# A transformer stack of attention, feed-forward, attention, feed-forward: the instruction order of the first attention, of GpSimd in the feed-forwards and of the row-maxima transfer is changed

## The diff under test

In the first attention the order of the programs of TensorE, ScalarE and VectorE changes within a block: the scores of the second sequence come ahead of the key projection, those of the next block's first sequence ahead of the transposes of the block after it; the maxima and their negation are two calls, with other work between them; the rotations of the keys follow the negation. What belongs to the hand-over (the layer norm of the first feed-forward block, the count of weight low parts and its flag) moves from the last block to the one before it, and TensorE does two transposes and one output projection ahead of its branch. On GpSimd in both feed-forwards the low part of gate chunk 2 (counted from 0) is computed behind that of gelu chunk 3. In the second attention the negation of the maxima stays where it was, and the DMA of the rows is issued behind the next exponential.

```diff
             def pe_body(pe, b, before, one, two):
+                pe_scores(pe, b, 1)
                 if one:
                     pe_proj(pe, n1, "k")
-                pe_scores(pe, b, 1)
+                for h in (1, 0):
+                    pe_probT(pe, b, 0, h)
                 if one:
                     pe_proj(pe, n1, "kr")
-                for h in range(HA):
-                    pe_probT(pe, b, 0, h)
-                if before:
-                    pe_out(pe, b.after(-1))
                 pe_pv(pe, b, 0)
                 if one:
                     pe_proj(pe, n1, "v")
+                if before:
+                    pe_out(pe, b.after(-1))
+                if one:
+                    pe_scores(pe, n1, 0)
                 if two:
                     pe_T(pe, n2)
-                if one:
-                    pe_scores(pe, n1, 0)
-                for h in (1, 0):
+                else:
+                    pe.wait_ge(s_tu, 2 * BLOCKS)
+                    nxt["pe_T"](pe, FIRST_BLOCK)
+                for h in (0, 1):
                     pe_probT(pe, b, 1, h)
                 if two:
+                    pe_proj(pe, n2, "qr")
                     pe_proj(pe, n2, "q")
-                    pe_proj(pe, n2, "qr")
+                else:
+                    pe.wait_ge(s_vr, BLOCKS)
+                    ffn["pe_total"](pe)
                 pe_pv(pe, b, 1)
...
             def dve_body(dve, b, before, one, two):
                 dve_inverse(dve, b, 0)
                 if two:
                     norm.dve_stats(dve, n2)
+                else:
+                    nxt["norm"].dve_stats(dve, FIRST_BLOCK)
                 dve_normalise(dve, b, 0)
+                dve_max(dve, b, 1)
+                if two:
+                    norm.dve_shift(dve, n2)
+                dve_negate(dve, b, 1)
                 if one:
                     dve_rope(dve, n1, "k")
-                dve_max(dve, b, 1)
-                if one:
                     dve_rope(dve, n1, "kr")
-                if two:
-                    norm.dve_shift(dve, n2)
-                if before:
-                    dve_update(dve, b.after(-1))
                 dve_inverse(dve, b, 1)
+                if not two:
+                    norm.dve_free(dve)
+                    nxt["norm"].dve_apply(dve, FIRST_BLOCK, True)
                 if one:
                     dve_v(dve, n1)
                 dve_normalise(dve, b, 1)
+                if before:
+                    dve_update(dve, b.after(-1))
                 if one:
                     dve_max(dve, n1, 0)
+                    dve_negate(dve, n1, 0)
                 if two and not is_block(b, 0):
                     ffn["beside"]["dve"](dve, n2)
                 if two:
+                    dve_rope(dve, n2, "qr")
                     dve_rope(dve, n2, "q")
-                    dve_rope(dve, n2, "qr")
+                else:
+                    ffn["dve_flag"](dve)
+                    nxt["dve_xlo"](dve, FIRST_BLOCK)
...
             def act_body(act, b, before, one, two):
+                act_normalise(act, b, 0)
                 if before:
                     act_out(act, b.after(-1))
-                act_normalise(act, b, 0)
-                for h in range(HA):
+                for h in (1, 0):
                     act_probT(act, b, 0, h)
...
             def pe_program(pe):
                 pe_scores(pe, LAST_BLOCK, 1)
-                pe.wait_ge(s_vr, BLOCKS)
-                ffn["pe_total"](pe)
+                for h in (1, 0):
+                    pe_probT(pe, LAST_BLOCK, 0, h)
+                pe_out(pe, LAST_BLOCK.after(-1))
...
+            GATES_BEHIND = ((0,), (1,), (), (2, 3))
             def pool_body(pool, b, before, one, two):
                 for c in range(KC):
                     pool_glo(pool, b, False, c)
-                    if one:
-                        pool_hlo(pool, b.after(1), c)
+                    for gate in GATES_BEHIND[c]:
+                        if one:
+                            pool_hlo(pool, b.after(1), gate)
...
                 nc.scalar.activation(nmT[half][:, :], misc[0:2 * GROUPS, :], ACT.Copy, scale=-1.0).then_inc(s_nm, 1)
+
+            def act_max_rows(act, m, half):
                 act.wait_ge(s_nm, HALVES * m.t + half + 1)
                 act.wait_ge(s_p1, STEPS * m.t + HALF * (half + 1))
                 act.dma_start(qs[m.odd][3 * DB::QUART, 2 * half:2 * half + 2, :].bitcast(F32), nmT[half][:, :].bitcast(F32))
...
                 for n in range(STEPS):
-                    for p in range(PAIRS):
-                        act_exp(act, b, n, p)
+                    act_exp(act, b, n, 0)
+                    if n == MAX1_AT + 1:
+                        act_max_rows(act, b, 1)
+                    if one and n == MAX0_AT + 1:
+                        act_max_rows(act, n1, 0)
+                    act_exp(act, b, n, 1)
```

More of the change, by code:

```diff
@@ L419, in pe_proj @@
                 elif which == "qr":
+                    pe.wait_ge(s_xT, t + 1)
                     project(misc[0], wA[:, WQR, :], xT).then_inc(s_qr, 1)
@@ L473, in pe_body @@
                 n1, n2 = b.after(1), b.after(2)
+                nxt = link["next"]
+                pe_scores(pe, b, 1)
                 if one:
                     pe_proj(pe, n1, "k")
-                pe_scores(pe, b, 1)
+                for h in (1, 0):
+                    pe_probT(pe, b, 0, h)
                 if one:
                     pe_proj(pe, n1, "kr")
-                for h in range(HA):
-                    pe_probT(pe, b, 0, h)
-                if before:
-                    pe_out(pe, b.after(-1))
                 pe_pv(pe, b, 0)
@@ L510, in pe_program @@
                 pe_scores(pe, LAST_BLOCK, 1)
-                pe.wait_ge(s_vr, BLOCKS)
-                ffn["pe_total"](pe)
+                for h in (1, 0):
+                    pe_probT(pe, LAST_BLOCK, 0, h)
+                pe_out(pe, LAST_BLOCK.after(-1))
             def pe_last(pe, parts):
                 nxt = link["next"]
-                pe_out(pe, LAST_BLOCK.after(-1))
-                for h in range(HA):
-                    pe_probT(pe, LAST_BLOCK, 0, h)
-                pe.wait_ge(s_tu, 2 * BLOCKS)
-                nxt["pe_T"](pe, FIRST_BLOCK)
                 pe_pv(pe, LAST_BLOCK, 0)
@@ L524, in pe_last @@
                 nxt["pe_gate"](pe, FIRST_BLOCK, 0, parts)
-                for h in (1, 0):
+                pe.wait_ge(s_ex, UNITS * BLOCKS)
+                nxt["pe_gate"](pe, FIRST_BLOCK, 1, parts)
+                for h in (0, 1):
                     pe_probT(pe, LAST_BLOCK, 1, h)
                 nxt["pe_T"](pe, SECOND_BLOCK)
-                pe.wait_ge(s_ex, UNITS * BLOCKS)
-                nxt["pe_gate"](pe, FIRST_BLOCK, 1, parts)
+                nxt["pe_gate"](pe, FIRST_BLOCK, 2, parts)
                 pe_pv(pe, LAST_BLOCK, 1)
-                for c in range(2, KC):
-                    nxt["pe_gate"](pe, FIRST_BLOCK, c, parts)
+                nxt["pe_gate"](pe, FIRST_BLOCK, 3, parts)
             def pe_tail(pe, at, c):
@@ L586, in act_body @@
                     act_xT(act, n2)
-                for h in (1, 0):
+                else:
+                    nxt["act_xhi"](act, FIRST_BLOCK)
+                for h in (0, 1):
                     act_probT(act, b, 1, h)
@@ L603, in act_program @@
                 nxt = link["next"]
+                act_normalise(act, LAST_BLOCK, 0)
                 act_out(act, LAST_BLOCK.after(-1))
-                act_normalise(act, LAST_BLOCK, 0)
-                for h in range(HA):
+                for h in (1, 0):
                     act_probT(act, LAST_BLOCK, 0, h)
                 act_exp(act, LAST_BLOCK, 1)
-                nxt["act_xhi"](act, FIRST_BLOCK)
                 act_normalise(act, LAST_BLOCK, 1)
                 nxt["act_tanh"](act, FIRST_BLOCK, 0)
-                for h in (1, 0):
+                for h in (0, 1):
                     act_probT(act, LAST_BLOCK, 1, h)
@@ L646, in dve_max, with dve_negate @@
                                      AX.X).then_inc(s_mx, 1)
+            def dve_negate(dve, b, s):
                 dve.wait_ge(s_mx, SEQS * b.t + s + 1)
@@ L716, in dve_program @@
                 dve_max(dve, b0, 0)
+                dve_negate(dve, b0, 0)
                 dve_rope(dve, b1, "q")
@@ L724, in dve_program @@
                 dve_inverse(dve, LAST_BLOCK, 0)
-                nxt["norm"].dve_stats(dve, b0)
                 dve_normalise(dve, LAST_BLOCK, 0)
-                ffn["dve_flag"](dve)
                 dve_max(dve, LAST_BLOCK, 1)
-                norm.dve_free(dve)
-                nxt["norm"].dve_apply(dve, b0, True)
+                dve_negate(dve, LAST_BLOCK, 1)
+                nxt["norm"].dve_stats(dve, b1)
                 dve_update(dve, LAST_BLOCK.after(-1))
                 dve_inverse(dve, LAST_BLOCK, 1)
-                nxt["dve_xlo"](dve, b0)
-                nxt["norm"].dve_stats(dve, b1)
                 dve_normalise(dve, LAST_BLOCK, 1)
```

(6 more changed lines are left out.)

## What the kernel has to compute

```python
x = x + attn_a(layernorm(x))   # x: (16, 256, 128), 2 heads of 64, half of each head rotated by position
x = x + ffn(layernorm(x))
x = x + attn_b(layernorm(x))   # 16 heads of 8, causal mask
x = x + ffn(layernorm(x))

# attn_a, attn_b: q, k, v projections; softmax(q @ k.T * scale) @ v; output projection and bias
def ffn(x):                    # ternary weights (-1, 0, 1), hidden width 512, a scale for each output
    h = silu(lin(x, w1)) * lin(x, w2)
    h = gelu(lin(h, h1))
    h = gelu(lin(h, h2))
    return lin(h, w3)
```

## The kernel as it stood

| what | value |
|---|---|
| median of 3 runs | 766.37 us |
| the profiled execution | 768.21 us, its span 766.4 us |
| busy, TensorE (PE) | 685.7 us, 89% |
| busy, VectorE (DVE) | 484.8 us, 63% |
| busy, ScalarE (ACT) | 454.9 us, 59% |
| busy, GpSimd (POOL) | 431.0 us, 56% |
| chain that ended last: PE, DVE, POOL, issue, ACT, DMA | 48%, 13%, 13%, 12%, 8%, 5% |
| idle time of PE ended by POOL's gelu low parts (L1129) | 15.1 us |

### Profiler output for the unedited kernel

The page is one execution under the profiler, slowest core; times in us unless marked ns, Lnnn a source line. Parts: engine busy times, 40 slices in busy tenths (PEclk is TensorE's granted clock), DMA queues, the critical chain, the costliest instruction groups (busy, mean ns, idle before and its releaser), DMA issues.

```text
span 766.4 us, 13977 instructions
## 1 busy us (share of the span) xinstructions
PE 685.7 (89%) x4706; PEld 472.0 (62%) x4706; DVE 484.8 (63%) x957; ACT 454.9 (59%) x801; POOL 431.0 (56%) x444
## 2 busy tenths in 40 slices
PE   3789896799999999999999999999878899999996
PEld 1455555477787777665555555555445777777784
DVE  6668885567555586456767767766658356675510
ACT  2677774555665565445656566666665555556663
POOL 4455441377867776433444544543555677777763
PEclk9999998899999999999999999999999999999998
DMA  6110320000000003531645654645111000000000
GB/s 182 39 38 20 62 27 2 0 1 1 0 1 0 0 0 99 177 111 43 209 147 177 239 169 156 229 140 180 57 63 41 16 15 15 14 0 15 15 15 27
DMA packets 33028, 52.47 MB, mean 68 GB/s; under 512 B 4560, under 2 KB 9680, under 8 KB 32976
## 3 DMA queue, kind: packets, MB, share of 16 engines
q1 hardware_dynamic: 32784, 51.53, 21.3%
q10 hardware_dynamic: 192, 0.26, 0.1%
HBM read 27.15 MB, written 24.38 MB: 67 GB/s over the span
## 4 chain that ended last, share of the span: by engine, by line
PE 48%; DVE 13%; POOL 13%; issue 12%; ACT 8%; DMA 5%; ACTq 1%; POOLq 1%; DVEq 0%; SPq 0%
PE banks L220 44%; POOL f_h_lo L1122 5%; POOL f_g_lo L1129 5%; ACT b_prob L1448 2%; DMA b_o_dram<-b_o 2%; DVE xn L182 2%; DVE a_mx L645 2%; PE banks L212 2%; ACT a_prob L548 1%; DMA b_den<-b_o_dram 1%; DVE a_prob L657 1%; DVE f_hidden L1072 1%; DVE a_straight L630 1%; PE banks L957 1%; DVE f_gate L1068 1%
## 5 line engine op out<-in xcount | busy, mean ns | idle before, releaser
L1129 POOL TENSOR_TENSOR f_g_lo<-f_gelu,f_g_hi 128x512 fp32r<-128x512 f32 x128 | 167.9, 1316 | 68.8 <-ACT f_g_hi L1024 68.5
L1023 ACT ACTIVATE f_gelu<-banks,cols 128x512 f32<-128x512 f32 x128 | 88.2, 689 | 141.9 <-PE banks L220 139.3
L220 PE MATMUL banks<-f_g_hi,whi 128*128 128x512 f32 x320 | 132.7, 415 | 15.1 <-POOL f_g_lo L1129 15.1
L1534 DVE TENSOR_REDUCE b_segment_max<-banks 128x6 f32<-128x768 f32 x128 | 116.2, 949 | 45.0 <-PE banks L220 44.6
L1644 POOL TENSOR_SCALAR_AFFINE_SELECT b_prob<-b_prob 128x512 f32<-128x512 f32 x128 | 81.7, 641 | 111.6 <-ACT b_prob L1448 111.4
L1448 ACT ACTIVATE b_prob<-banks 128x768 f32<-128x768 f32 x128 | 102.6, 809 | 63.4 <-PE banks L220 55.0
L220 PE MATMUL banks<-f_g_lo,whi 128*128 128x512 f32 x320 | 128.1, 400 | 0.0
L1122 POOL TENSOR_TENSOR f_h_lo<-f_hidden,f_h_hi 128x512 fp32r<-128x512 f32 x60 | 77.5, 1292 | 58.7 <-DVE f_h_hi L1075 58.7
L220 PE MATMUL banks<-f_h_hi,whi 128*128 128x512 f32 x256 | 104.4, 408 | 3.2 <-POOL f_h_lo L1122 2.7
L220 PE MATMUL banks<-f_h_lo,whi 128*128 128x512 f32 x256 | 102.1, 399 | 0.0
L1024 ACT ACTIVATE f_g_hi<-banks,cols 128x512 fp32r<-128x512 f32 x128 | 87.1, 680 | 0.0
(11 more groups left out here) (124 smaller groups left out, 1052.1 us busy)
## 6 DMA issues: line engine op xcount, KB each, us to landing
f_h_hi<-b_q_dram SPq DMA_DIRECT2D x16, 512.0 KB, 4.0
f_h_lo<-b_k_dram SPq DMA_DIRECT2D x16, 512.0 KB, 5.0
b_o_dram<-b_o SPq DMA_DIRECT2D x8, 1024.0 KB, 4.3
b_q_dram<-b_q_hi SPq DMA_DIRECT2D x16, 256.0 KB, 3.2
b_k_dram<-b_k_hi SPq DMA_DIRECT2D x16, 256.0 KB, 3.3
w_stage<-in_wF SPq DMA_DIRECT2D x8, 352.0 KB, 3.2
b_q_dram<-b_q_lo SPq DMA_DIRECT2D x8, 256.0 KB, 3.4
b_k_dram<-b_k_lo SPq DMA_DIRECT2D x8, 256.0 KB, 3.8
```

The costliest lines, as they stand in the source:

```text
L220: return nc.tensor.matmul(out, lhsT, rhs, start=start, stop=stop)
L1023: nc.scalar.activation(gf[c % 2][:, :], z_bank[c % 2], ACT.Gelu, scale=scale).then_inc(s_gf, 1)
L1129: nc.gpsimd.tensor_tensor(lo[:, c, :], gf[c % 2][:, :], hi[:, c, :].bitcast(F32), ALU.subtract).then_inc(s_glo[c % 2], 1)
L1534: nc.vector.reduce_max(seg[:, g, s, 2 * p:2 * p + 2, :], first_pass[:, 2 * p:2 * p + 2, 0:3 * P].rearrange("p b (c k) -> p b c k", c=3), A ...
```

## Timing with the edit

New time over old: 0.9783, so faster.

The changed kernel takes 750.04 us (median of 4 runs, 748.6 to 750.28) against 766.43 us of the kernel before, timed beside it: a ratio of 0.9783, with a 95% interval of 0.9766 to 0.98, or 16.4 us less. The profiled execution took 750.22 us, its span is 748.3 us.

A forecast was written before the change was run, and what follows sets the result against it. Each of the four stages was taken to have its own bound, with TensorE busy 48.45 of 50 us in a feed-forward. Savings of 10 + 5 + 4 + 3 = 22 us gave 744 us, range 734 to 757 us.

The forecast's parts named there:

- GpSimd's order in the feed-forwards: Both feed-forwards: gate chunk 2's low part moved behind lets TensorE start second hidden product up to 1.28 us sooner; 10 us.
- The second attention: Second attention: 0.56 us of issuing the maxima leave the path to the next exponential, twice a block; 3 us off.
- The inner order of the first attention: First attention: transposes and normalisation leave the next block's score chain; 0.7 us in each of 7 blocks, 5 us off.
- The hand-over: First attention to first feed-forward: layer norm and flag come a block sooner, the branch itself stays; 4 us off.
- The rival: First attention: key rotations and VectorE's earlier work lengthen the score loop 2.5 us in 7 blocks, 784 us; slower: chance 0.04.

## Afterwards

### Why the prediction was right, and which of its terms were off

The forecast was 744 us with a range of 734 to 757; the kernel took 750.04 us. The direction and the places were right; no size of the four parts was. The main cause of the 16.4 us: waits on the path of TensorE were taken out or shortened in three places, and each place gives its share alone. With only the first attention and its hand-over changed the kernel is 9.0 us faster by the medians (ratio 0.9876), with only the DMA of the row maxima issued behind the next exponential 5.8 us (0.9937, which is 4.8 us), with only GpSimd's order changed 4.5 us (0.9939). The largest single piece is the earlier hand-over from the first attention to the first feed-forward, 6.7 us. The three ratios multiply to 0.9754, which would be 18.9 us less; together they give 16.4 us. The 2.5 us between are within what the single intervals leave open.

- **GpSimd's order in the feed-forwards: counted with 10 us, measured 4.5. This is the term that was mis-sized.** The mechanism was right: GpSimd was the chain in front of the second hidden product, and with the low part of a gate chunk out of it TensorE is busy 49.94 of 50 us instead of 48.45. A steady block shrinks from 22.55 to 21.78 us, by 0.8 us. But the forecast counted 0.7 us in each of 14 blocks and 1.28 us in the first of each stage (by these figures even 11 us, not 10). Only four steady blocks in each stage show it: 90.2 us for four before, 87.1 us with this part alone, in both feed-forwards, and one more block of the second gives 0.9 us. The first blocks gave nothing in the first feed-forward (52.4 us from its first tanh to its first update of x, against 51.3) and 0.5 us in the second. In the first feed-forward the seventh block gives 1.1 us back (25.7 us instead of 24.6): TensorE waits 2.3 us instead of 0.5 for the layer norm of the second attention's first block, since it arrives earlier and the layer norm itself took 4.0 us instead of 3.0. The longest wait for a gelu low part, 2.9 us in the last block, stays, since there no gate chunk stood in front. In all, TensorE's waits for gelu low parts fell from 15.1 to 4.3 us with this part alone, 10.8 us, and the kernel gained 4.5: in part other waits took their place (1.8 us more for the layer norm above, and 1.2 us more, from 2.1 to 3.3, for the second attention's transposed outputs on GpSimd); the rest isn't accounted for.
- **The second attention: counted with 3 us, measured 4.8 by the ratio and 5.8 by the medians.** TensorE's 7.1 us of waits for exponentials between 350 and 500 us fell to 0.7, and a steady block is 1.35 us shorter. The forecast took a third of the wait; in the steady blocks nearly all of it went. The measured figure mixes executions with different clocks: of ten, the three with a mean granted clock of 0.968 took 767.0 to 768.3 us, about what the kernel before took, and the other seven, at 0.974 to 0.982, took 757.6 to 763.3.
- **The inner order of the first attention: counted with 5 us, measured 2.3.** The round of a steady block fell from 14.0 us to 13.2 (maxima at 59.2, 73.2, 87.2 us before; 56.7, 69.9, 83.0, 96.4 us after), as forecast. At the sixth such mark the changed kernel is 5.7 us ahead (109.3 against 115.0), but at the stage's last maxima only 2.9 (122.4 against 125.3). With the inner order alone it was 3.5 us there, 4.3 us at the first tanh and 1.7 at the first update of the feed-forward. So some of the gain is lost in the stage's last blocks, and some behind the old hand-over; the cause of either loss stays open.
- **The hand-over: counted with 4 us, measured 6.7** (765.24 us with the inner order alone, 758.54 us with the hand-over as well). The pause at TensorE's branch stays, 3.2 us instead of 5.1. With two transposes and a projection put back behind the branch the kernel took 747.94 us, a ratio of 0.9734 against the changed kernel's 0.9783, so the gain isn't in what was put ahead of it. What is left is that the layer norm, the flag and the first gate products come sooner; these were not separated, and the clock has a share: from 120 to 170 us its mean is 0.86 with the inner order alone and 0.90 with the hand-over as well.

The first attention and its hand-over together were forecast with 9 us and gave 9.0, by two errors that cancel: that is luck. The rival, a score loop longer by 2.5 us a block because VectorE does more ahead of the maximum, didn't come: the loop became shorter, although VectorE is now at 28.00 of 30 us.

The clock took part of what was left, and the forecast had no term for it. This window of the kernel after, in the second attention, is from the profiled execution:

```profile
513.00:514.00 1.00, 0.44 (x4) 0.33 (x4) 0.94 (x2) 0.38 (x2) 0.63 (x1) 1.00 0.00 0
514.00:515.00 1.00, 0.43 (x2) 0.13 (x2) 1.00 (x2) 0.50 (x1) 0.34 (x1) 0.86 0.15 33
515.00:516.00 1.00, 0.91 (x3) 0.13 (x2) 0.28 (x1) 0.00 (x0) 0.30 (x1) 0.50 0.00 0
...
523.00:524.00 1.00, 1.00 (x16) 0.65 (x16) 0.69 (x1) 0.27 (x1) 0.00 (x0) 0.50 0.06 16
524.00:525.00 1.00, 1.00 (x16) 0.34 (x8) 1.00 (x2) 0.54 (x1) 0.30 (x1) 0.52 0.00 0
525.00:526.00 1.00, 1.00 (x13) 0.63 (x10) 0.13 (x1) 0.33 (x1) 1.00 (x2) 1.00 0.00 0
```

VectorE had waited 2.0 us for the DMA of the softmax denominators, until 513.06 us, and the maxima that TensorE needed came late. TensorE was less than half busy for 2 us; then its granted clock fell from 1.00 (2.4 GHz) to 0.50 (1.2 GHz) for about 10 us, though it was fully busy nearly all of that time. The Trainium skill says in "TensorE: Matmul & The Clock Gate", section "What's actually happening", that "the default state is throttled, and activity releases the throttle"; this trace agrees, the clock coming back at 525 us after stretches of full activity. What it cost is seen beside the like block of two kernels whose clock stayed up: the kernel before, and the changed kernel with one layer norm moved in the first feed-forward (748.65 us). In this order, with the changed kernel last, these are the stretches between the fifth and the sixth update of x:

```profile
517.50:544.30 26.80, 24.44 (x314) 14.49 (x316) 18.80 (x32) 16.34 (x22) 11.99 (x17) 1.00 0.36 126
501.50:528.30 26.80, 24.93 (x320) 14.83 (x320) 17.80 (x31) 16.55 (x23) 12.04 (x17) 1.00 0.37 125
498.00:530.20 32.20, 29.47 (x320) 17.10 (x320) 17.99 (x32) 16.58 (x23) 11.99 (x17) 0.84 0.32 110
```

It took 32.2 us instead of 26.8, and TensorE was busy longer with the same instructions. The same happened, smaller, in the seventh block of the first feed-forward, behind the wait for the layer norm:

```profile
276.00:278.00 2.00, 0.13 (x1) 0.16 (x2) 1.95 (x4) 0.81 (x2) 1.38 (x2) 1.00 0.01 4
278.00:280.00 2.00, 2.00 (x10) 1.68 (x10) 1.93 (x4) 0.60 (x1) 0.00 (x0) 0.80 0.00 0
280.00:282.00 2.00, 2.00 (x6) 1.51 (x6) 0.05 (x1) 0.73 (x2) 1.27 (x1) 0.50 0.03 8
```

That block took 27.1 us; with only GpSimd's order changed, behind the same wait of 2.3 us but at a clock of 1.00, it took 25.7. The two falls together cost about 6.8 us in this one execution (an estimate: 5.4 and 1.4 us against the like blocks), about as much as the time lies above the forecast. How much of the whole time this costs varies: four executions of the changed kernel had mean clocks of 0.972 to 0.977 and spans of 748.5 to 746.8 us.

### What to carry to other kernels

On an engine with a fixed order, move what nobody needs yet out from in front of what the bottleneck waits for, but price it by the bottleneck's idle time in that stage, and only for the blocks that are really steady: the first, the last and those that carry the next stage's beginning have other chains. A stage that gets faster arrives sooner at the next stage's preparation; look at what that waits for, since it takes back the first part of the gain. A hand-over between stages, where layer norm, flag and branch stand in a row, can be worth more than a reordering that acts in every block: here 6.7 us on top of the reordering, against 2.3 for the reordering alone. And the sum of a wait isn't what its removal gives: 10.8 us of waits for gelu low parts went, and 4.5 us were gained.

### What the runs showed of the hardware

The same VectorE instruction (L182, 128x128 elements) takes four times as long in some places. In the kernel after, between 272 and 280 us (count, minimum, median and maximum in ns):

```profile
L182 DVE TENSOR_SCALAR xn<-X,mv,rstd x4: 335/1274/1345, 273.7 to 276.4; 128x128 f32<-128x128 f32 x4
```

And all engines over the same four instructions:

```profile
273.70:277.75 4.05, 1.91 (x9) 1.20 (x7) 3.99 (x4) 2.27 (x4) 3.68 (x3) 1.00 0.00 2
```

GpSimd was busy 3.68 of the 4.05 us, with gelu low parts of about 1.27 us each, and three of the four instructions took about as long as one of those. The kernel before took 2.99 us for the same four, two long and two short, with GpSimd busy 2.51 us of it. The Trainium skill's "SBUF — State Buffer", section "SBUF: two separate sides", says that the port pair which VectorE and GpSimd share is a lock that one of them holds for a whole instruction, where VectorE's instruction is in a two-port mode or has two inputs in SBUF. The durations agree with it; in which mode these instructions ran no run here shows. So a fuller GpSimd can lengthen VectorE's chain, here by 1 us just where TensorE waits for it. A negation of four numbers a row, 0.16 to 0.17 us otherwise, took 0.99 us at 110.6 us in the kernel after, and it ended with the GpSimd instruction beside it (start, length):

```profile
110.57 0.99 DVE L656 TENSOR_SCALAR a_nm<-a_mx 128x4 f32<-128x4 f32 x1
110.27 1.27 POOL L773 TENSOR_TENSOR X<-X,rows 128x512 f32<-128x512 f32 x1
```
